# Two transformer layers on one core: layer 0 attention by groups of four heads, and a shorter threshold bracket in layer 1

### What is the reference?

```python
xn = _layernorm(x); x = x + _L0_attn_ref(xn, ...) + _L0_ffn_ref(xn, ...)
xn = _layernorm(x); x = x + _L1_attn_ref(xn, ...) + _L1_ffn_ref(xn, ...)

# layer 0 attention: 32 heads of 16, 8 key/value heads, causal
scores = einsum('bhsd,bhtd->bhst', xq, keys) * scale          # rope on xq, keys
probs = softmax(where(causal, scores, -inf)); out = probs @ values @ w_o

# layer 1 attention: the same sizes, but each row keeps its 128 largest draft scores
draft = einsum('bhqd,bhkd->bhqk', qr, kr) + (neg where q < k)
_, draft_indices = jax.lax.top_k(draft, 128)                   # num_remain = 128
mask = 0 at draft_indices and neg elsewhere; neg where q < k
attn = softmax(draft / sqrt(HD) + mask); out = attn @ v @ Wo.T

# layer 0 FFN: x @ W_up.T + a LoRA picked by the top-1 of 4 experts
# layer 1 FFN: 4-bit weights (16 codes, one absmax per 64), silu(g) * u, hidden 1792
```

### Which lines change?

Layer 0 attention is replaced. It runs 16 units of four heads that share a key/value head. A first pass of score matmuls (`chunk`) gives only row maxima; these are split in three bf16 parts, turned, and put on the partitions of a small operand. A second pass makes the scores with keys on the partitions, the negated maximum added by a matmul with ones, so that the exponentials come out as V needs them, without a transpose of P; the sums of a row come from a column of ones in V. K and Q have four buffers. Work is laid out in 20 steps a unit:

```diff
+        def group_tensor(pe, b):
+            def scores(s, k, u):
...
+                for a in range(2):
+                    nc.tensor.matmul(out[a], b["ones"][32 * a:32 * a + 3, :], b["NM", k % 2][32 * a:32 * a + 3, :, q0:q0 + wide],
+                                     start=True, stop=False)
+                for a in range(2):
+                    mm = nc.tensor.matmul(out[a], b["K", k][:, c * P:(c + 1) * P], b["Q", k][:, 2 * a:2 * a + 2, q0:q0 + wide],
+                                          start=False, stop=(c < 2 * p))
...
+            def values(s, k, u):
...
+                for h in range(4):
+                    mm = nc.tensor.matmul(OT_BANK[32 * h:32 * h + 32, 2 * P - wide:2 * P], b["V", k % 2][:, c, :],
+                                          b["PT", slot(s)][:, h, 0:wide], start=(c == 0), stop=(c == 2 * p + 1))
...
+                nc.scalar.activation(b["PT", slot(s)][:, :, 0:wide],
+                                     score_banks(s).rearrange("p a (h q) -> p (a h) q", h=2)[:, :, 0:wide],
+                                     ACT.Exp).then_inc(sem("p_ready_0"), 1)
```

The buffers of GpSimd's dequantisation get their own space, it loads its next tile ahead, and it joins the other engines' barriers at the sixth instead of the fourth; three instead of five of the 14 pairs of down chunks are done before layer 1's brackets:

```diff
-DOWN_EARLY = 5
-POOL_JOINS = 4
+DOWN_EARLY = 3
+POOL_JOINS = 6
...
-            down_chunks(pool, dw, 0, 2)
-            barrier(pool, POOL_JOINS)
-            down_chunks(pool, dw, 2, DOWN_EARLY)
-            barrier(pool, POOL_JOINS + 1)
+            down_chunks(pool, dw, 0, DOWN_EARLY)
+            pool.wait_ge(sem("phase_ended"), 4 * (POOL_JOINS - 1))
```

```diff
+TARGET = TOP - 4.0
+FROZEN = 8.5
+FAR = 1000.0
...
-        def bracket(eng, e, b, tmp, k, rs, signed):
-            target = TOP - 3.5
...
-            ts(up, c["cnt"], TOP + 0.25, None, ALU.is_gt)
-            ts(down, c["cnt"], TOP - WINDOW + 0.75, None, ALU.is_lt)
...
+        def bracket(eng, e, b, tmp, k, rs):
...
+            value = probe[:, :, 1, :]
+            ts(flag[:, :, 0, :], value, -FROZEN, None, ALU.is_gt)
+            ts(flag[:, :, 1, :], value, FROZEN, None, ALU.is_lt)
+            for end in range(2):
+                tt(move[:, :, end], probe, ends[:, :, end], ALU.subtract)
             eng.drain()
...
+            for end in range(2):
+                tt(move[:, :, end], move[:, :, end],
+                   flag[:, :, end:end + 1, :].to_broadcast([P, heads, 2, NB - 1]), ALU.mult)
             eng.drain()
...
+            tt(ends, ends, move, ALU.add)
             eng.drain()
...
+            tt(gap, ends[:, :, 0], ends[:, :, 1], ALU.subtract)
             eng.drain()
...
+            ts(gap[:, :, 1, :], gap[:, :, 1, :], 1.0, 1.0, ALU.max, ALU.mult)
+            tt(gap[:, :, 0, :], gap[:, :, 0, :], value, ALU.mult)
             eng.drain()
             if eng is nc.gpsimd:
...
+                tt(gap[:, :, 1, :], gap[:, :, 1, :], b["minus"][:, rs, 1:NB], ALU.pow)
             else:
...
+                e.reciprocal(gap[:, :, 1, :], gap[:, :, 1, :])
             eng.drain()
...
+            tt(gap[:, :, 0, :], gap[:, :, 0, :], gap[:, :, 1, :], ALU.mult)
             eng.drain()
...
+            tt(probe[:, :, 0, :], probe[:, :, 0, :], gap[:, :, 0, :], ALU.subtract)
             eng.drain()
...
-                g.memset(b["cols"][:, :, j:j + 1], float(width(j)))
+                g.memset(b["excess"][:, :, j:j + 1], float(width(j) - 2 * TARGET))
...
-                dve.tensor_scalar(u3, c["cnt"], TOP - WINDOW + 0.5, None, ALU.is_ge)
-                dve.tensor_scalar(u4, c["cnt"], TOP + 0.5, None, ALU.is_lt)
+                dve.tensor_scalar(u3, cnt, TOP - WINDOW + 0.5, None, ALU.is_ge)
+                dve.tensor_scalar(u4, cnt, TOP + 0.5, None, ALU.is_lt)
```

More of the change, by code:

```diff
@@ L50, with max_chunks, chunk_steps @@
 ONE_DMA = 16
-DOWN_EARLY = 5
-POOL_JOINS = 4
+DOWN_EARLY = 3
+UNITS = 2 * KV
+STEPS = [(p, c) for p in range(NB // 2) for c in range(2 * p + 2)]
+NSTEP = len(STEPS)
+LAST_STEP = [max(s for s, (q, _) in enumerate(STEPS) if q == p) for p in range(NB // 2)]
+def max_chunks():
+    halves = [[], []]
+    for j in range(NB):
+        for lo in range(0, P * (j + 1), 512):
+            wide = min(512, P * (j + 1) - lo)
+            together = min(4, 512 // wide)
+            for h in range(0, 4, together):
+                halves[j // 4].append((j, lo, wide, tuple(range(h, h + together))))
+    return halves
+CHUNKS = max_chunks()
+NCHUNK = len(CHUNKS[0]) + len(CHUNKS[1])
+FIRST_AT, LAST_AT = 2, 17
+def chunk_steps():
+    cost = [wide * len(heads) + 128 for _, _, wide, heads in CHUNKS[0] + CHUNKS[1]]
+    at = [FIRST_AT + (LAST_AT - FIRST_AT + 1) * sum(cost[:n]) // sum(cost) for n in range(NCHUNK)]
+    return [[n for n in range(NCHUNK) if at[n] == step] for step in range(NSTEP + 1)]
+CHUNKS_AT = chunk_steps()
+PARTS_AT = [next(s for s in range(NSTEP) if len(CHUNKS[0]) - 1 in CHUNKS_AT[s]), LAST_AT]
+TURN_MAX_AT = [PARTS_AT[0] + 2, PARTS_AT[1] + 2]
+RING = 4
+GROUP_BUFFERS = 4
+POOL_JOINS = 6
+TARGET = TOP - 4.0
+FROZEN = 8.5
+FAR = 1000.0
 def kernel_program(nc, poly, x, wqkv0, wo0, wup, gate_lora, expert_bias, lora_b, wqkv1, wo1,
@@ new lines, in load @@
+            def load(m, c, u):
+                q_d, am_d = ((gate_q, gate_am), (up_q, up_am))[m]
+                k, cols = u % 2, slice(u * DQ, (u + 1) * DQ)
+                pool.dma_start(b["q", k][:, :], q_d[bass.ts(c, P), cols]).then_inc(sem(f"dq_moved{k}"), 16)
+                for h in range(2):
+                    pool.dma_start(b["am", k][64 * h:64 * h + 64, :],
+                                   am_d[bass.ds(c * 2 + h, 1), cols].to_broadcast([64, DQ])).then_inc(sem(f"dq_moved{k}"), 16)
@@ new lines, in tile @@
+            def tile(m, c, u, following):
+                k, n, cols = u % 2, (c + m * KC) * 2 + u // 2, slice(u * DQ, (u + 1) * DQ)
+                if following:
+                    load(*following)
+                pool.wait_ge(sem(f"dq_moved{k}"), n * 64 + 48)
+                nc.gpsimd.tensor_tensor(b["token"][:, :], b["token"][:, :], b["token"][:, :], ALU.mult)
+                dequantise(pool, nc.gpsimd, b["q", k][:, :], b["am", k][:, :], b["res", k][:, :],
+                           b["sign"][:, :], b["mag"][:, :], b["acc"][:, :])
+                pool.dma_start(w_d[m][bass.ds(c, 1), :, cols].rearrange("a p n -> (a p) n"),
+                               b["res", k][:, :]).then_inc(sem(f"dq_moved{k}"), 16)
@@ L431, in dequantise_gate_up @@
+            load(0, 0, 0)
+            for m in range(2):
+                with pool.Fori(0, KC - 1) as c:
+                    for u in range(4):
+                        tile(m, c, u, (m, c, u + 1) if u < 3 else (m, c + 1, 0))
+                for u in range(4):
+                    tile(m, KC - 1, u, (m, KC - 1, u + 1) if u < 3 else (1, 0, 0) if m == 0 else None)
             for k in range(2):
@@ L453, in attend_buffers @@
                         b[n, k] = sb(c, f"{n}{k}", [P, 2, NB])
+                    b["probe", k] = sb(c, f"probe{k}", [P, 2, 2, NB])
+                    b["ends", k] = sb(c, f"ends{k}", [P, 2, 2, 2, NB])
                     b["junk", k] = sb(c, f"junk{k}", [P, SEQ], BF16)
-                for n in [f"{e}{n}" for e in "pv" for n in range(1, 9)] + ["theta", "half", "minus", "cols"]:
+                for e in "pv":
+                    b[f"{e}flag"] = sb(c, f"{e}flag", [P, 2, 2, NB])
+                    b[f"{e}move"] = sb(c, f"{e}move", [P, 2, 2, 2, NB])
+                    b[f"{e}gap"] = sb(c, f"{e}gap", [P, 2, 2, NB])
+                for n in ["v1", "v2", "v3", "v4", "theta", "half", "minus", "excess"]:
                     b[n] = sb(c, n, [P, 2, NB])
@@ L471, in attend_buffers @@
             return b
-        STATE = ("max", "ssq", "t", "nt", "cnt", "lo", "clo", "hi", "chi", "kap", "blo", "bhi")
+        STATE = ("max", "ssq", "cnt", "nt")
         def width(j):
@@ L743, in attend_scalar @@
                 over_waves(act, wave1)
-        def bracket(eng, e, b, tmp, k, rs, signed):
-            target = TOP - 3.5
-            up, down, dlo, dclo, dhi, dchi, move, step = (b[f"{tmp}{n}"][:, rs, 1:NB] for n in range(1, 9))
-            c = {n: b[n, k][:, rs, 1:NB] for n in STATE}
+        def bracket(eng, e, b, tmp, k, rs):
             ts, tt = e.tensor_scalar, e.tensor_tensor
-            cnt = b["cnt", k][:, signed, 1:NB]
-            tt(cnt, cnt, b["cols"][:, signed, 1:NB], ALU.add)
+            probe, ends = b["probe", k][:, rs, :, 1:NB], b["ends", k][:, rs, :, :, 1:NB]
+            flag, move, gap = b[f"{tmp}flag"][:, rs, :, 1:NB], b[f"{tmp}move"][:, rs, :, :, 1:NB], b[f"{tmp}gap"][:, rs, :, 1:NB]
+            heads = rs.stop - rs.start
+            value = probe[:, :, 1, :]
[3 more added lines that the diff above has]
+                tt(move[:, :, end], probe, ends[:, :, end], ALU.subtract)
@@ L764, in bracket @@
-            for d, new, old, _ in ends:
-                tt(d, new, old, ALU.subtract)
-            eng.drain()
[L767 to L772, removed]
-            eng.drain()
-            for d, _, old, _ in ends:
-                tt(old, old, d, ALU.add)
-            eng.drain()
@@ L777, in bracket @@
```

(244 more changed lines are left out.)

155 lines of the change are left out of this document (116 added, 39 removed).

### What did one profiled run look like?

The page is one execution under the profiler, slowest core; times in us unless marked ns, Lnnn a source line. Parts: engine busy times, 40 slices in busy tenths (PEclk is TensorE's granted clock), DMA queues, the critical chain, the costliest instruction groups (busy, mean ns, idle before and its releaser), DMA issues.

```text
span 6031.2 us, 100564 instructions
## 1 busy us (share of the span) xinstructions
PE 3091.4 (51%) x22800; PEld 1807.0 (30%) x22800; DVE 3437.0 (57%) x8676; ACT 2992.8 (50%) x7070; POOL 3725.6 (62%) x10291
## 2 busy tenths in 40 slices
PE   6878888887612322232232233233242322369998
PEld 3455555554301211121121112122121211234443
DVE  5556666663555667567566656767667676630001
ACT  0145555551156655666665566666676666610000
POOL 7777777776667777777777777665656666400000
PEclk8889999998855655566566556566565666689999
DMA  2221212113300000000000000000000000020002
GB/s 73 66 56 45 51 41 50 48 39 74 87 17 10 10 19 10 10 16 13 10 10 19 10 10 17 8 8 14 8 14 7 8 14 7 3 89 7 7 0 63
DMA packets 352318, 161.05 MB, mean 27 GB/s; under 512 B 289200, under 2 KB 309936, under 8 KB 351824
## 3 DMA queue, kind: packets, MB, share of 16 engines
q1 hardware_dynamic: 273616, 115.32, 8.0%
q0 software_dynamic: 11648, 33.05, 1.8%
q10 hardware_dynamic: 66560, 8.39, 0.9%
HBM read 111.04 MB, written 45.61 MB: 26 GB/s over the span
## 4 chain that ended last, share of the span: by engine, by line
POOLq 25%; POOL 17%; issue 17%; PE 13%; DVE 2%; DMA 1%; DVEq 0%; ACT 0%; SPq 0%; ACTq 0%
PE banks L1234 6%; POOLq L793 5%; POOLq L395 4%; PE banks L1242 3%; POOLq L391 3%; POOL p L765 2%; POOL p L768 2%; PE banks L1170 1%; POOLq L856 1%; POOLq L808 1%; POOL lo L775 1%; PE banks L231 1%; POOL p L784 1%; POOLq L803 1%; POOLq L795 1%
## 5 line engine op out<-in xcount | busy, mean ns | idle before, releaser
L671 ACT ACTIVATE junk<-S,nt 128x256 bf16<-128x256 f32 (+6 forms) x1568 | 1280.5, 818 | 1027.6 <-POOLq L808 906.4
L550 PE MATMUL banks<-identf,P 128*128 128x128 f32 x4608 | 820.0, 312 | 1731.1 <-DVE P L1073 1675.2
L550 PEld LDWEIGHTS banks<-identf,P 128*128 128x128 f32 x4608 | 583.8, 161 | 1882.1 <-issue 1585.4
L942 DVE TENSOR_SCALAR_CACHE_REDUCE S<-banks 128x128 f32<-128x128 f32 (+7 forms) x512 | 382.5, 753 | 572.5 <-PE banks L537 571.1
L535 PE MATMUL banks<-K,Q 128*128 128x512 bf16 (+3 forms) x1536 | 498.0, 385 | 360.4 <-DMA K<-qkT 294.1
L620 ACT ACTIVATE PT<-banks 128x512 f32<-128x512 f32 (+3 forms) x1024 | 460.2, 478 | 317.4 <-PE banks L550 311.1
L567 PE MATMUL banks<-PT,V 128*32 128x128 f32 x9216 | 602.5, 300 | 25.1 <-ACT PT L620 24.9
L1073 DVE SCALAR_TENSOR_TENSOR P<-S,theta,E 128x128 f32<-128x128 f32 (+7 forms) x512 | 439.7, 862 | 189.5 <-issue 88.4
L563 PE MATMUL banks<-PT,zeroV 128*32 128x128 f32 x1536 | 211.5, 368 | 590.8 <-ACT PT L620 522.3
L638 ACT ACTIVATE P<-banks,nmax 128x128 f32<-128x128 f32 (+7 forms) x512 | 377.1, 737 | 274.7 <-DVE nmax L913 220.3
L913 DVE TENSOR_REDUCE nmax<-banks 128x1 f32<-128x128 f32 (+7 forms) x512 | 386.4, 755 | 173.1 <-PE banks L537 126.8
(11 more groups left out here) (230 smaller groups left out, 7695.4 us busy)
## 6 DMA issues: line engine op xcount, KB each, us to landing
Q<-qkT SPq DMA_DIRECT2D x512, 64.0 KB, 2.1
K<-qkT SPq DMA_DIRECT2D x512, 32.0 KB, 1.9
qkT<-parts SPq DMA_DIRECT2D x96, 160.0 KB, 2.4
attended<-O ACTq DMA_DIRECT2D x64, 128.0 KB, 2.5
o<-attended SPq DMA_DIRECT2D x32, 256.0 KB, 3.4
gate_up_weights<-dq_res POOLq DMA_DIRECT2D x32, 224.0 KB, 2.3
w_gu<-gate_up_weights SPq DMA_DIRECT2D x14, 512.0 KB, 9.0
xin<-in_x SPq DMA_DIRECT2D x16, 256.0 KB, 2.8
```

Of the source, the lines that this page charges most:

```text
L550: mm = nc.tensor.transpose(pt_ps(m)[:, c, :], b["P", n % 2][:, at:at + P], identf[:, :])
L671: nc.scalar.activation(b["junk", (n + k) % 2][:, 0:cols], b["S", k][:, r, x:x + cols], func, accum_out=b[result, k][:, r, j:j + 1], **more ...
L942: dve.tensor_scalar(b["S", k][:, r, x:x + width(j)], s_ps(n)[:, 0:width(j)], 1.0, None, ALU.mult, ALU.max, accum_out=b["max", k][:, r, j:j ...
```

### What were the times without the change?

| | |
|---|---|
| time, median of 3 | 6048.96 us (6047.1 to 6060.88) |
| span of the profiled execution | 6031.2 us |
| GpSimd busy | 3725.6 us (62%) |
| DVE busy | 3437.0 us (57%) |
| TensorE (PE) busy | 3091.4 us (51%) |
| ScalarE (ACT) busy | 2992.8 us (50%) |
| exact selection (match_replace) | none |

### What was expected?

The prediction took DVE to bound layer 1, with the exact selection in each of 32 waves, about 550 us a wave. Sum: 6,049 + 13,980 - 250 = about 19,800 us, range 17,600 to 22,500.

### Did it help?

The kernel after takes 21,362.25 us (median of 4 runs, 21,356.59 to 21,367.99) against 6,048.03 us before (median of 4): 3.53 times as long, interval [3.5264, 3.5364].

The account below looks back on a forecast made before the run.

Parts of the forecast that it names:

- one forbidden count in nine: Layer 1 bracket: of nine counts it may freeze, 120 to 128, choose refuses 120, so the selection was expected every wave.
- the price of the selection: Layer 1, DVE: 16 rounds of MAX8 and match_replace on 14 tiles, with overheads, forecast at 466 us a wave.
- 0.3 had been put: Exact selection on DVE: two drains and a loop step, estimated at 0.3 us a round, 67 us in all.
- The rest of the wave: Layer 1 wave outside the selection: DVE's other work, 73 us, plus short waits, within a wave of about 550 us.
- 250 had been taken off for layer 0: Layer 0 attention, near 1,040 us: no transposes of P or half-empty steps, but scores computed twice; 250 us off.
- The other side: Layer 1: no row ends at 120, or few waves have one; kernel near 5,400 us; faster given 0.06.
- 12 us off a wave: Layer 1 without selection: the cheaper bracket takes some 12 us off each wave, 400 us in all.

### Why was the prediction right?

**The main cause.** The new bracket stops moving a row at counts 120 to 128, while the test that accepts a row still asks for 121 to 128. In every one of the 32 waves of layer 1 some row stays at 120, and the kernel then runs its exact selection, 16 rounds of MAX8 and match_replace on 14 tiles, for the whole wave: 7,168 rounds, none before. With the test's limit lowered to 119.5 and nothing else changed the kernel takes 5,154.39 instead of 21,362.25 us, with no selection at all. With the bracket's lower limit raised by one count instead it takes 5,156.73. In the other direction, the kernel before with its bracket let off at 120 goes from 6,040.82 to 21,621.11 us. The prediction had named this mechanism from the two limits in the code, and, from one forbidden count in nine and 1,792 rows a wave, that it would strike every wave.

**The size.** 19,800 us were forecast, 1,562 too few, inside the range of 17,600 to 22,500. The term that was too small is the price of the selection, put at 466 us a wave. Measured, by the groups of the kernel after, in us per round: MAX8 0.828, match_replace 0.809 (0.82 and 0.827 were assumed), and then 0.092 for a MATCH_VALUE_LOAD that match_replace brings with it and (2,401.9 + 525.7) / 7,168 = 0.408 of idle time for drains and loop. For all of that 0.3 had been put, a guess with no row behind it; it came to 0.500. That is 2.137 us a round and 479 a wave. Copy, mask and add with their idle time are 1,039 / 32 = 32 us. Together 511 us. The rest of the wave, 597.8 - 511 = 87 us, was forecast as 84. The 48 us a wave that were missing make 1,530 of the 1,562 us; most of the rest is that the first bracket came 199 us earlier, where 250 had been taken off for layer 0. The load that the price left out is also what the Trainium skill shows: in "Vector Engine (DVE) Microarchitecture Reference", section "The match/index hardware and the swap-based sort pattern", MATCH_VALUE_LOAD is the load of the eight values to be matched that has to come first. The trace agrees, with one load for each of the 7,168 match_replace.

**Layer 0.** The forecast took 250 us off for the grouped attention, more than reached the end. With the old bracket put back, so that the rest of the change stood alone, the kernel took 5,896.15 us, 145 less than before. In that kernel the first output matmul behind layer 0's attention starts at 1,085.6 instead of 1,386.1 us, 300 earlier, and ScalarE's first pass over layer 1's scores at 1,373.5 instead of 1,664.0, 290 earlier. But the first bracket on DVE is only 191 earlier (1,572.3 instead of 1,763.2 us), and a wave is 114.4 instead of 113.1 us, 1.3 x 31 = 40 back. The missing 100 us at the start are one wait: ScalarE's first count waits 100.2 us for GpSimd's first threshold, and 127.1 in the kernel after. By the trace GpSimd's own work hardly got earlier: its last gate and up store is issued at 1,293.1 us with the old bracket put back and at 1,317.1 in the kernel after, where it was 1,314.6 before, and its early down chunks still come behind that. The kernel before, then the one with the old bracket put back (in ns min/median/max, then first and last start in us):

```profile
L1170 PE MATMUL banks<-wo,oT x256: 592/592/1214, 1386.1 to 6027.2; 128*128 128x512 f32 x128
L429 POOL DMA_DIRECT2D gate_up_weights<-dq_res x32: 638/646/652, 45.7 to 1314.6; - x32
```

```profile
L1548 PE MATMUL banks<-wo,oT x256: 592/592/1214, 1085.6 to 5874.7; 128*128 128x512 f32 x128
L470 POOL DMA_DIRECT2D gate_up_weights<-dq_res x32: 635/646/871, 48.8 to 1293.1; - x32
```

The wait, with the old bracket put back and in the kernel after (in us: total, times, longest):

```profile
ACT junk L720 <- POOLq L911: 100.2, 1, 100.2
```

```profile
ACT junk L726 <- POOLq L890: 127.1, 1, 127.1
```

Whether fewer early down chunks would give these 100 us back was not tried. That the four further waves that now carry a down chunk explain the 1.3 us a wave was not tried either.

**The other side.** The prediction gave 0.06 to no selection, with 12 us off a wave and 5,400 us in all. That is the path the kernel takes once the mistake is mended, but the wave loses more, 22.7 us (91.7 with the new bracket, 114.4 with the old one), and it ends at 5,154. Before, six brackets of GpSimd followed one another on the chain of waits of a wave, at some 12 us each; the new one takes 6.3. ScalarE's idle time before its counts falls from 1,151.8 to 176.7 us. The forecast let only 12 us of this come back. Of the 34 us or so that six shorter brackets save, 22.7 reached the wave. By the trace the chain then leaves GpSimd: DVE has 27% of it, where it had 1% with the old bracket, and between 1,700 and 3,400 us DVE and ScalarE are busy for 1,358.85 and 1,339.61 of 1,700 us. That a still shorter bracket would gain little follows from this, but was not tried.

### What carries over to other kernels?

Where a fast path and its fallback are split by a test, the limits of whatever steers towards the test and of the test itself must be the same set; here one count in nine, held by one and refused by the other, cost 16,200 us (21,362 - 5,154), and only the time and the instruction counts tell of it. Count the instructions that exist only in the fallback before looking at anything else: 7,168 = 32 x 14 x 16 says at once that it is taken each time. A gain in the fast path (here 742 us) can be hidden wholly behind such a fallback.

### What did the runs show of the hardware that I had not expected?

MATCH_REPLACE8, which replaces the eight values that MAX8 found, costs no more than a MAX8 over the same tile: 409 ns at 256 elements and 1,209 at 1,024, beside 428 and 1,228, so about 1.04 ns for each further element in both. Its MATCH_VALUE_LOAD of 92 ns comes on top. The groups of the kernel after by shape:

```profile
L1075 DVE MAX8 top<-Y 128x8 f32<-128x1024 f32 x1024 | 1257.1, 1228 | 335.0 <-issue 325.8
L1077 DVE MATCH_REPLACE8 Y<-top,Y 128x1024 f32<-128x1024 f32 x1024 | 1237.6, 1209 | 0.0
...
L1075 DVE MAX8 top<-Y 128x8 f32<-128x256 f32 x1024 | 437.9, 428 | 388.5 <-issue 383.9
L1077 DVE MATCH_REPLACE8 Y<-top,Y 128x256 f32<-128x256 f32 x1024 | 418.4, 409 | 0.0
```

The idle time ahead of each MAX8 is 0.33 us at 1,024 elements and 0.38 at 256. It hardly depends on the width, which is why it weighs most on the narrow tiles. In the chain of waits it is the step of the loop (L1074, with issue around it) more than the drains: between the end of one round and the MAX8 of the next, in the kernel after (start us, length us, what):

```profile
10198.82 0.06 issue
10198.88 0.04 DVEq L1074
10198.92 0.03 issue
10198.95 0.06 DVEq L1074
10199.01 0.15 issue
10199.16 1.23 DVE top L1075
```

The drain behind match_replace runs beside it and ends with it; the one behind MAX8 is 0.03 of the 525.7 / 7,168 = 0.073 us ahead of the value load.
